# Two-layer relational graph kernel: order of the last edge tile of each layer, first node rows, and the closing steps

**Profiler page.** How to read it: one execution, slowest core, us unless ns; L and a number is a source line. 1 busy time by engine, 2 the same in 40 slices (tenths; PEclk the granted TensorE clock), 3 DMA queues, 4 the chain that set the end, 5 groups by cost and what they waited for, 6 DMA issues and landing times.

```text
span 2328.9 us, 50012 instructions
## 1 busy us (share of the span) xinstructions
PE 2259.1 (97%) x13524; PEld 1996.9 (86%) x13524; DVE 1933.0 (83%) x5816; ACT 1141.4 (49%) x2664; POOL 1280.5 (55%) x999
## 2 busy tenths in 40 slices
PE   6998999999999979999999999999999999999996
PEld 5787888888888858888888888879999999999996
DVE  6776788877887777777777777778999999999997
ACT  4333333333333322222222222227888888888886
POOL 3223655544444334444444444436888888888887
PEclk9999999999999989999999999999999999999998
DMA  9997777766543334444444445446778877877784
GB/s 346 387 397 218 225 230 220 224 201 214 174 118 87 76 77 90 89 90 90 90 89 90 90 90 144 90 102 215 279 276 283 280 276 278 285 278 276 278 286 142
DMA packets 187552, 452.42 MB, mean 194 GB/s; under 512 B 23851, under 2 KB 95307, under 8 KB 187463
## 3 DMA queue, kind: packets, MB, share of 16 engines
q1 hardware_dynamic: 134470, 396.21, 48.6%
q0 software_dynamic: 50272, 52.68, 15.0%
q10 hardware_dynamic: 2720, 2.62, 0.3%
HBM read 259.02 MB, written 192.42 MB: 194 GB/s over the span
## 4 chain that ended last, share of the span: by engine, by line
PE 32%; DVE 23%; issue 8%; POOL 1%; DVEq 0%; DMA 0%; ACT 0%; POOLq 0%; ACTq 0%
PE psM L625 29%; DVE cst L1153 6%; DVE dst_row L1131 5%; DVE psM L1122 5%; DVE dst_row L1138 2%; DVE psS L1164 2%; PE psT L575 1%; DVE loA L888 1%; DVE loB L888 1%; DVE cnr L1144 1%; PE psS L588 0%; PE psS L586 0%; PE psM L669 0%; DVE cnr L1147 0%; PE psM L694 0%
## 5 line engine op out<-in xcount | busy, mean ns | idle before, releaser
L991 DVE SCALAR_TENSOR_TENSOR xg<-psM,cw,xg 128x256 f32<-128x256 f32 x1568 | 684.6, 478 | 316.1 <-PE psM L625 313.9
L625 PE MATMUL psM<-basis_hi,hiA 128*128 128x512 f32 x1960 | 790.4, 403 | 13.1 <-DVE loA L888 13.1
L625 PE MATMUL psM<-basis_lo,hiA 128*128 128x512 f32 x1960 | 769.8, 393 | 0.0
L625 PE MATMUL psM<-basis_hi,loA 128*128 128x512 f32 x1960 | 769.0, 392 | 0.0
L494 POOL DMA_INDIRECT agg<-magg,sidx x136 | 217.7, 1601 | 530.9 <-ACT magg L772 469.0
L625 PEld LDWEIGHTS psM<-basis_hi,loA 128*128 128x128 f32 x1960 | 369.6, 189 | 83.7
L625 PEld LDWEIGHTS psM<-basis_hi,hiA 128*128 128x128 f32 x1960 | 369.7, 189 | 77.3 <-issue 10.3
L625 PEld LDWEIGHTS psM<-basis_lo,hiA 128*128 128x128 f32 x1960 | 372.0, 190 | 61.3
L741 ACT ACTIVATE xg<-psM,cw 128x256 f32<-128x256 f32 x392 | 164.5, 471 | 351.7 <-DVE xg L1103 236.4
L552 POOL TENSOR_TENSOR xg<-dst_row,xg 128x512 f32<-128x512 f32 x196 | 254.0, 1296 | 125.8 <-DVE dst_row L1138 125.7
L545 POOL TENSOR_TENSOR xg<-xg,b_bc 128x512 f32<-128x512 f32 x196 | 253.4, 1293 | 7.2 <-issue 7.2
(11 more groups left out here) (100 smaller groups left out, 4369.1 us busy)
## 6 DMA issues: line engine op xcount, KB each, us to landing
xg<-in_x_dram SPq DMA_DIRECT2D x196, 512.0 KB, 5.4
agg<-agg_init SPq DMA_DIRECT2D x194, 512.0 KB
basis_raw<-agg SPq DMA_DIRECT2D x98, 512.0 KB, 6.6
dst_row<-agg SPq DMA_DIRECT2D x98, 512.0 KB, 4.1
out_dram<-xg SPq DMA_DIRECT2D x97, 512.0 KB, 4.8
pre_e<-xg SPq DMA_DIRECT2D x98, 128.0 KB, 3.9
xg<-pre_e SPq DMA_DIRECT2D x98, 128.0 KB, 3.4
dst_row<-in_dst_dram SPq DMA_DIRECT2D x10, 625.0 KB, 12.1
```

The source lines that it names most:

```text
L625: last = pe.matmul(psM[b][:], h[:, k % 2, kh * P:(kh + 1) * P], w[:, kh, b * W2:(b + 1) * W2], start=(n == 0), stop=(n == 3 * KH - 1))
L991: dve.scalar_tensor_tensor(out=acc[:, s, j], in0=psM[b][:, j * D:(j + 1) * D], scalar=cw[:, s, n + 2:n + 3], in1=acc[:, s, j], op0=ALU.mul ...
```

**Starting point.**

| what | us |
| --- | --- |
| layer 1 edges, until the last scatter is issued | 0 to 833.70 |
| first product of layer 2 edges, start | 844.72 |
| last product of layer 2 edges, start | 1564.11 |
| first rows h0 on ACT, start | 1568.88 |
| first self product of the node loop on PE, start | 1573.56 |
| first and last agg2 add on DVE (L1122), starts; 196 of them | 1581.61, 2313.69 |
| node statistics of the second half on DVE: five operations from, reciprocal and product after them | 1566.70; 1.38 and 0.36 |
| one closing sum on POOL (L552), mean | 1.296 |
| busy share of the span, PE / DVE / ACT / POOL | 97 / 83 / 49 / 55 % |

**Computes.**

```python
h = relu(layernorm(x))                       # x: 50000 x 256, float32
def layer(h, basis, comp, loop_w, bias):     # 12500 edges, 10 bases of 256 x 256
    msg = sum_b comp[etype][:, b] * (h[src] @ basis[b])
    msg = msg * exp(-0.1 * age)              # age: from the edge weight, scaled to at most 1
    return segment_sum(msg, dst) + bias + h @ loop_w
a = relu(layer(h, basis1, ...)); a = relu(layer(a, basis2, ...))
out = x + layernorm(a + h) * ln_g + ln_b
```

**Patch.** In the last tile of each layer the message of the tile before it is split, summed over shared destinations and copied out earlier: ahead of the last tile's own first operations on ACT and DVE, and after PE's second block instead of the fourth. The last tile's comparison (same) and its index are made during the tile. In layer 2, ACT makes the rows h0 of the first two node blocks during the last tile; PE transposes both before it sums the last tile's duplicates. The node statistics of the second half move from ahead of the loop into its steps 0, 2 and 3. For the last two blocks DVE does the scaling of the odd one and both closing sums in place of POOL, ACT takes the output ahead of the deviation in the draining steps, and each of the two blocks is stored alone.

```diff
@@ SP: store
+                    for i in range(2):
+                        sp.wait_ge(c_oz, i + 1)
+                        sp.dma_start(new_rows(out)[:, half(i)], xg[P - NEW:P, s, half(i)]).then_inc(c_out[s], 16)
...
@@ POOL: node loop
-                    if ran(q - 5, NQ):
+                    if ran(q - 5, NQ - 2):
...
-                    if k % 2 == 1 and ran(q - 4, NQ):
+                    if k % 2 == 1 and ran(q - 4, NQ - 2):
...
@@ PE: edge tiles
-                            if b == 3 and ran(t - 1, ET):
-                                combine_duplicates(t - 1, (k - 1) % 2)
+                            last_tile = isinstance(t, int) and t == ET - 1
+                            if b == (1 if last_tile else 3) and ran(t - 1, ET):
+                                if not (l == 1 and isinstance(t, int) and t == ET):
+                                    combine_duplicates(t - 1, (k - 1) % 2)
@@ PE: node loop, after the transposes of h0(q + 2)
+                    if isinstance(q, int) and q == -1:
+                        combine_duplicates(ET - 1, (ET - 1) % 2)
@@ ACT: edge tiles
+                    if t == ET - 1:
+                        hi_msg(t - 1)
                     if t < ET:
                         start_e(t)
-                    if t > 0:
+                    if t == ET - 1 and l == 1:
+                        magg_e(t - 1)
+                        for q in range(2):
+                            h0_c(0, q, q)
+                    if t > 0 and t != ET - 1 and not (l == 1 and t == ET):
                         hi_msg(t - 1)
...
-                    if t > 0:
+                    if t > 0 and not (l == 1 and t >= ET - 1):
                         magg_e(t - 1)
@@ ACT: ahead of the node loop, and in it
-            act.wait_ge(e[1]["smm"], ET)
-            act.wait_ge(n_sum[1], 4)
-            act.activation(rstd[:, HC:2 * HC], rstd[:, HC:2 * HC], ACT.Sqrt, bias=eps[:], scale=0.25).then_inc(n_std[1], 1)
...
+                    if isinstance(q, int) and q == -2:
+                        hi_msg(ET - 1)
+                    if isinstance(q, int) and q == -1:
+                        magg_e(ET - 1)
+                    drain = isinstance(q, int) and q >= NQ
+                    if ran(q - 2, NQ) and not drain:
+                        std_c(q, k)
+                    if isinstance(q, int) and q == 2:
+                        act.wait_ge(n_sum[1], 4)
+                        act.activation(rstd[:, HC:2 * HC], rstd[:, HC:2 * HC], ACT.Sqrt, bias=eps[:], scale=0.25
+                                       ).then_inc(n_std[1], 1)
+                    if ran(q + 3, NQ) and not (isinstance(q, int) and q + 3 < 2):
+                        h0_c(it, k + 3, q + 3)
...
+                    if drain and ran(q - 2, NQ):
+                        std_c(q, k)
@@ DVE: edge tiles
+                        final = isinstance(t, int) and t in (ET - 1, ET)
                         if before:
...
-                            same_e(t - 1, 1 - s)
+                            if not (final and t == ET):
+                                same_e(t - 1, 1 - s)
+                        if final:
+                            lo_messages(t - 1, 1 - s)
+                            if t == ET - 1 and l == 0:
+                                count_e(t - 1, 1 - s)
+                                detour_e(t - 1)
+                                index_e(t - 1)
                         if here:
                             combine(t, s, 1)
...
                             combine(t, s, 2)
+                        if final and t == ET - 1:
+                            same_e(t, s)
+                            if l == 0:
+                                count_e(t, s)
+                                detour_e(t)
+                                index_e(t)
...
@@ DVE: node loop
-            aggregate_nodes(1)
-            finish_nodes(1)
...
+            def close_c(q):
+                xs = xg[:, x_slot(q), half(q)]
+                if q % 2 == 1:
+                    dve.wait_ge(c_o, q - 1)
+                    dve.wait_ge(c_y, q + 1)
+                    dve.tensor_tensor(yg[:, 1], y_odd[:, q // 2 % 2], g_bc[:, :, :].rearrange("p j d -> p (j d)"),
+                                      ALU.mult).then_inc(c_ygz, 1)
+                    dve.wait_ge(c_ygz, 1)
+                else:
+                    dve.wait_ge(c_yge, q // 2 + 1)
+                dve.wait_ge(c_xb, q + 1)
+                dve.tensor_tensor(xs, yg[:, q % 2], xs, ALU.add).then_inc(c_oz, 1)
...
+                    if isinstance(q, int) and q == 0:
+                        aggregate_nodes(1)
+                    if isinstance(q, int) and q == 3:
+                        finish_nodes(1)
...
+                    if q - 4 in (NQ - 2, NQ - 1):
+                        close_c(q - 4)
```

More of the change, by code:

```diff
@@ L235, in rgcn_kernel @@
         c_o = sem("c_o")
+        c_ygz = sem("c_ygz")
+        c_oz = sem("c_oz")
         def after(eng, s, count):
@@ L421, in store @@
             def store(g, s):
-                sp.wait_ge(c_o, 2 * g + 2)
                 if isinstance(g, int) and g == NG - 1:
-                    sp.dma_start(new_rows(out), xg[P - NEW:P, s]).then_inc(c_out[s], 16)
+                    for i in range(2):
+                        sp.wait_ge(c_oz, i + 1)
+                        sp.dma_start(new_rows(out)[:, half(i)], xg[P - NEW:P, s, half(i)]).then_inc(c_out[s], 16)
                 else:
+                    sp.wait_ge(c_o, 2 * g + 2)
                     sp.dma_start(rows(out, g), xg[:, s]).then_inc(c_out[s], 16)
@@ L444, in _ @@
             for i in range(XC):
-                sp.wait_ge(c_out[i], 16 * len([g for g in range(NG) if (g + 2) % XC == i]))
+                sp.wait_ge(c_out[i], 16 * len([g for g in [*range(NG), NG - 1] if (g + 2) % XC == i]))
         @block.gpsimd
@@ L727, in norm_e, with h0_c @@
                                ).then_inc(e[0]["z"], 1)
+            def h0_c(it, j, q):
+                if j % 2 == 0:
+                    act.wait_ge(c_x[x_slot(j)], 16 * (it + j // TA + 1))
+                if isinstance(q, int) and q == 0:
+                    act.wait_ge(e[1]["same"], ET)
+                    act.wait_ge(n_nmr[0], 1)
+                if isinstance(q, int) and q == TA:
+                    act.wait_ge(n_nmr[1], 1)
+                after(act, c_v, q - 7)
+                for r in range(2):
+                    o = r * D
+                    c = bass.ds(2 * q + r, 1)
+                    last = act.activation(h0[:, j % HD, o:o + D], xg[:, x_slot(j), half(j)][:, o:o + D], ACT.Relu,
+                                          bias=nmr[:, c], scale=rstd[:, c])
+                last.then_inc(c_h0, 1)
             for l in range(2):
@@ L820, in _, with std_c @@
             act.wait_ge(e[1]["mm"], NBK * ET)
-            act.wait_ge(e[1]["smm"], ET)
-            act.wait_ge(n_sum[1], 4)
-            act.activation(rstd[:, HC:2 * HC], rstd[:, HC:2 * HC], ACT.Sqrt, bias=eps[:], scale=0.25).then_inc(n_std[1], 1)
+            def std_c(q, k):
+                act.wait_ge(c_mv, q - 1)
+                after(act, c_rstd, q - 3)
+                act.activation(cstd[:, k % 2], cmv[:, :, 1], ACT.Sqrt, bias=eps[:]).then_inc(c_std, 1)
             def nodes_c(it):
@@ L1070, in edges @@
                                 dve.wait_ge(s_dst_row, 16 * ROW_PARTS)
-                            same_e(t - 1, 1 - s)
+                            if not (final and t == ET):
[6 more added lines that the diff above has]
+                                index_e(t - 1)
                         if here:
                             combine(t, s, 1)
-                        if before:
+                        if before and not final:
                             lo_messages(t - 1, 1 - s)
@@ L1077, in edges @@
                             measure_e(t + 2, (k + 2) % TE, it + (k + 2) // TE)
-                        if before and l == 0:
+                        if before and not final and l == 0:
                             count_e(t - 1, 1 - s)
@@ L1107, in _, with lo2_c @@
                     split_loop(1)
-            aggregate_nodes(1)
-            finish_nodes(1)
             dve.wait_ge(e[1]["mm"], NBK * ET)
-            dve.wait_ge(e[1]["smm"], ET)
+            def lo2_c(q, s):
+                dve.wait_ge(c_hi2, q + 2)
+                split_lo(loB[:, s], psH[s], hiB[:, s], W2, c_lo2)
+            def close_c(q):
[10 more added lines that the diff above has]
+                dve.tensor_tensor(xs, yg[:, q % 2], xs, ALU.add).then_inc(c_oz, 1)
             def nodes_c(it):
@@ L1132, in nodes_c @@
                                                  op0=ALU.max, op1=ALU.add).then_inc(c_v, 1)
+                    if q == NQ - 2:
+                        lo2_c(q, (k + 1) % 2)
                     if k % 2 == 0 and ran(q - 4, NQ):
@@ L1154, in nodes_c @@
                         last.then_inc(c_st, 1)
[L1155 to L1158, removed]
+                    if ran(q + 1, NQ) and q != NQ - 2:
```

(1 more changed line is left out.)

**Predicted.** The prediction took three short places, each bound by a chain of waits, with gains that add up: 1.6 + 2.5 + 2.3 = 6.4 us of 2329.33 us. It forecast 2322.7 us, range 2318 to 2327 us.

**Outcome.** Run time stayed within half a per cent, down by 0.37%.

The changed kernel took 2321.80 us in the median of 11 runs (2314.61 to 2324.82), beside 2329.79 us of the kernel before (11 runs, 2324.43 to 2331.98). The ratio of the runs is 0.9963, with a 95% interval of 0.9955 to 0.9971: faster by 0.37%. By the medians it is 8.0 us. The forecast was 2322.7 us.

The account below looks back on a forecast made before the run.

Parts of the forecast that it names:

- The middle term: End of layer 2 into the node loop: 3.0 us earlier first add, less 1.7 us statistics, plus 1.2 us idle regained, net 2.5 us.
- End of layer 1: Last scatter, freed from the late scatter before it, goes 1.6 us earlier, and the first gather and layer 2 with it.
- Start of the node loop: agg2's load goes from 1576.03 to 1574.5 us, lands some 4 us later; first add 3.0 us earlier, at about 1578.6 us.
- The loop itself: DVE sets the pace, one agg2 add per 3.75 us; moved statistics take back 1.7 us, 1.2 us of early idling is regained.
- End of the kernel: After four DVE operations of about 0.69 us, the last store leaves at about 2321.2 instead of 2323.49 us: 2.3 us.

**Why the total held and three of its terms did not.**

**The main cause.** The change is worth 8.0 us by the medians. Two parts carry it: 3.8 us come from three operations taken off POOL at the very end, since the span ends a fixed 5.4 us after POOL's last operation, and about 4.1 us from the earlier start of the node loop, where the early rows bring 2.4 us and the earlier scatters the other 1.7 us, but only together with the early rows. With the end put back as it was, the time from the last agg2 add to the end of the span went from 11.4 to 15.2 us, the value of the kernel before. With the rows late and the statistics back ahead of the loop, the first agg2 add came 16.39 us after the last message instead of 12.05 us, beside 16.16 us before.

**The total.** 2322.7 us were forecast and 2321.8 us measured. (The forecast's own sum, 2329.33 less 6.4 us, gives 2322.9 us.) The direction held, but the terms were 1.6, 2.5 and 2.3 us, and the runs put them at under 1, 3.4 to 4.4 and 3.8 us: errors that partly cancel, so that the nearness of the total is in part luck. The middle term counts from the last message to the last agg2 add, 748.24 us before and 743.85 to 744.79 us in the five kernels that leave that stretch as the change has it.

**End of layer 1: the scatter moved as forecast, but for another reason, and most of the gain was lost.** The forecast was that the last scatter, freed from a late one ahead of it, goes 1.6 us earlier and layer 2 with it; what then limits it was to be a landing that takes 6.20 us. The scatter did go 1.56 us earlier, but this agreement is luck: the scatter ahead of it waited for no landing and went 2.7 us earlier, and the last one then waited for its own sums on ACT. Two things, read from the traces and not tested by a run, took the gain.

The first gather of layer 2, issued 15.8 to 16.1 us after the last-but-one message instead of 18.2 us, now starts while DVE still splits the basis and takes its reciprocal. In seven of eight traces with the new order it held POOL 2.35 to 3.76 us, not 1.54 us, and ended 0.1 to 0.3 us after one of these DVE operations. In the eighth, the changed kernel's own, the second gather took 1.99 us instead of 1.57 us and ended 0.15 us after the reciprocal. The first product of layer 2 came 21.4 to 23.8 us (mean 23.0) after that message, where the one trace before has 23.9 us. That DVE holds the gather up is read from these times; no run took the DVE operations away.

The second is PE's granted clock, which had fallen to 0.50 (1.2 GHz) while PE stood idle between the layers. In the changed kernel's trace the first product came 2.50 us earlier than before, but layer 2 up to its last-but-one message only 1.16 us. First of the kernel before, then of the changed kernel (each row a stretch with its length, busy time and count of PE, PE's weight loads, DVE, ACT and POOL, then the granted clock, the DMA engines' busy share and GB/s):

```profile
844.00:846.00 2.00, 1.28 (x3) 1.12 (x4) 0.42 (x1) 0.12 (x1) 1.69 (x2) 0.50 0.46 61
846.00:848.00 2.00, 2.00 (x6) 1.55 (x6) 0.00 (x0) 0.26 (x1) 0.72 (x2) 0.58 0.81 148
848.00:850.00 2.00, 2.00 (x11) 1.62 (x10) 0.68 (x2) 0.96 (x3) 1.00 (x1) 1.00 0.16 14
```

```profile
838.00:840.00 2.00, 2.00 (x6) 1.54 (x6) 0.00 (x0) 0.23 (x1) 1.70 (x2) 0.50 0.55 76
840.00:842.00 2.00, 2.00 (x6) 1.43 (x5) 0.00 (x0) 0.61 (x2) 0.55 (x1) 0.50 0.60 79
842.00:844.00 2.00, 2.00 (x10) 1.75 (x9) 0.88 (x2) 0.39 (x1) 0.00 (x0) 0.84 0.14 21
```

The clock was back at 1.00 at 26.8 us after the last-but-one message before, and at 27.3 us after it now; in the eight traces with the new order at 26.5 to 29.9 us. So the earlier products ran at the lower clock, 6 instead of 11 in 2 us: 5.9 us of them in place of 3.0 us. An estimate from these times is 2.9 us more at half speed, 1.5 us lost of the 2.5 us, which leaves 1.0 us beside the measured 1.16 us. Over the eight traces the way to the last-but-one message of layer 2 was 737.3 us in the mean beside 737.5 us, and the first product 0.9 us earlier, which leaves 0.2 to 0.9 us of the forecast's 1.6 us.

**Start of the node loop: the right limit, two of its terms off.** The forecast took agg2's arrival as what sets the first add after the change, 3.0 us earlier than before. That is so: the add waits 3.19 us for the load. The forecast did not say what the add had waited for before. It was PE, whose first self products ran at a granted clock of 0.50; agg2 was there at about 13.8 us after the last message (an estimate: the load issued at 10.58 us, and 3.2 us to land as in the trace after), and the add came at 16.16 us. So the advance has two steps: early rows without the earlier sums gave 16.16 to 13.73 us (measured with the duplicates' sums put back late), the earlier sums 13.73 to 12.05 us, and earlier sums without early rows nothing (16.39 us). The early rows were tested together with the moved statistics, not without them. The advance was 4.1 us and not 3.0 us, mostly because the load took 3.2 us and not the 4 us put in; in the six traces with both steps the add came at 11.52 to 12.05 us.

The load itself went 1.7 us earlier, near the 1.5 us forecast, but the last scatter ahead of it went 3.7 us earlier (2.95 us after the last message instead of 6.67 us). From its issue to that of the load it took 5.9 us instead of 3.9 us, while the DMA engines were 0.94 busy (window from 1562 us) where they had been 0.60 busy (window from 1574 us before). So about 2 us of the scatter's lead were not passed on; that the loads of x running beside it are the reason is not shown by a run.

**The loop itself.** That DVE sets the pace, so that PE's head start of 6 us is not kept and the statistics moved into the loop count in full, held. PE's first self product moved from 8.11 to 2.08 us after the last message, and the add by only 4.1 us. Loops of 732.1 to 732.7 us stand beside 732.08 us before, the forecast was 0.5 us longer; and with the 1.7 us of statistics put into the wait ahead of the first add the loop took 730.70 us.

**End of the kernel: the wrong operation.** The forecast took the last store as what ends the kernel, leaving 2.3 us earlier by DVE's faster sums. But the span ends 5.35 to 5.43 us after POOL's last operation in all ten traces, whatever the store does, and nearly all of this is a DRAIN on POOL's queue that ends 0.2 us ahead of the span. It took 6.45 to 6.46 us in nine traces, from the start of POOL's last operation. In the tenth, a memory fill of 0.95 us added on POOL lengthened it to 7.34 us and moved the end by 0.84 us; a product added on DVE ahead of the last store moved that store by about 0.5 us and the end not at all. POOL lost one scaling and two sums of 1.26 us, 3.78 us, which is the measured 3.79 us. The store in halves brings nothing: with one store in its place the end took 11.38 us, though SP's own DRAIN then came less than 0.1 us ahead of the end of POOL's. The order on ACT and DVE was not put back alone, but the operations that POOL kept start at the same places after the last agg2 add as before. What the DRAIN waits for the trace does not show. In the changed kernel SP's DRAIN came 0.5 us ahead, so more work taken off POOL should gain about that and no more (not run).

**What to carry to other kernels.**

Where a start waits for several chains, look up which one ended last before pricing an earlier arrival of another: here the rows and the scatters each stood behind the other, and either alone gave less than both. Operations taken off one engine at the end are worth what that engine's own end is worth; find which engine's last operation, with its closing DRAIN, keeps a fixed distance to the end of the span, in more than one trace. Work that is made earlier gains less where PE's granted clock is still low: at the start of layer 2 more than half of a lead of 2.5 us was lost. And work moved into a loop should go into a wait that the trace shows (the 3.19 us ahead of the first add), not behind it.

**What the runs showed of the hardware.**

DVE operations with two operands in SBUF slow down beside POOL's sums. DVE's first closing sum started 0.08 us after POOL's last sum, took 1.74 us where the next one alone took 0.69 us, and ended 0.56 us after POOL's. With late rows the statistics took 1.35, 1.31 and 1.56 us beside POOL's four bias sums. Beside POOL's memory fill, which reads nothing, DVE's product of two SBUF operands took its usual 0.68 us. The Trainium skill, page "SBUF — State Buffer", section "Who interferes with whom", states that a DVE instruction with two SBUF inputs contends with a GpSimd instruction that reads SBUF, not with one that only writes it; these three numbers agree.

The same 1.05 us on DVE cost nothing at the end of the kernel, since POOL ended it.

PE's granted clock stayed at 1.00 where the node loop begins once PE had rows to transpose right after the last edge product. Before, PE stood idle for 1.92 us, summed the duplicates and stood idle for another 2.80 us; the clock was at 0.50 from the window at 1568 us on, until the one from 1578 us (0.96). With late rows and the statistics in the loop, PE stood idle for 3.25 us and the clock was at 0.50 in the windows from 1582 and 1584 us.

POOL's closing DRAIN lasted 5.15 to 5.16 us beyond POOL's last operation in all ten traces. In the traces before and after, DVE's took 0.7 us, ACT's 1.6 and 1.1 us, and SP's 0.01 us.
